# Batch 0 in four quarters of 256 tokens, the growth term of the keys as a rank-3 product, and a new order of weight pieces and LayerNorm tiles

### What does this kernel compute?

```
# per batch and channel, over the tokens t (w = -exp(..), u given), k = layernorm(x), v = ctx
no = max(o, u + kt);  A = exp(o - no);  E = exp(u + kt - no)
y  = (A * p + E * vt) / (A * q + E)
no2 = max(w + o, kt); p = exp(w+o-no2) * p + exp(kt-no2) * vt;  q = exp(w+o-no2) * q + exp(kt-no2)

x = x + tanh(g_xattn) * y
D = gelu(fp16(layernorm(x)) @ W0.T + bias0) -> fp16           # 1024 -> 4096
x = x + tanh(g_ffn) * fp16(D @ W1.T + bias1)                  # 4096 -> 1024
```

### Which lines change?

Batch 0 gets four pieces of 256 tokens (units 0 to 31); `FIRST`, the number of its units, goes from 24 to 32. `lessen_x`, `grow` and its load of 512 KB are gone. Instead max(w,0)*64 is split in three fp16 parts (six small GpSimd instructions), transposed on TensorE to three rows `wrows` and multiplied with a row of -t/64 (`trow`) as a product of rank 3 that begins the accumulation in the key bank. The keys are then added with a product of the normalised tile and the identity, in fp32, where a transpose stood before. `LAG` goes from 25 to 22. The tables of the batch are laid out anew: twelve units stand ahead of the early phase, the other twenty in ten pairs (`PAIR_SLOT`); the second LayerNorm is done two tiles at a time, at the slots of `TOKEN_SLOT` and `CHANNEL_SLOT`; GpSimd's list is ordered by unit (`LOW_BEFORE`), and so are SP's loads and stores. The tables `BY_PE`, `LOW_WITH` and `END_WITH` are empty: no low half is formed by TensorE.

```diff
-FIRST = 3 * CB
+FIRST = 4 * CB
-LAG = 25
+LAG = 22
+HEAD = 2 * LAG - NB
+AHEAD = 12
+PAIR_SLOT = (1, 9, 19, 23, 26, 30, 41, 44, 47, 53)
+TOKEN_SLOT = {2: 17, 3: 17, 4: 39, 5: 39, 6: 60, 7: 60}
+CHANNEL_SLOT = {2: 19, 3: 19, 4: 43, 5: 43, 6: 63, 7: 63}
+HIGH_WITH = ((), (0,), (1, 2), (3, 4), (5,), (6, 7, 8), (), (9,), (10, 11, 12), (), (), ())
+LOW_BEFORE = {1: (0, 1), 2: (2,), 3: (3,), 4: (4,), 5: (5,), 6: (6, 7), 8: (8,), 9: (9, 10), 10: (11,), 11: (12,),
+              12: (13, 14, 15), 14: (16, 17), 15: (18,), 16: (19, 20, 21), 17: (22,), 21: (23,), 22: (24,), 23:
...
+POWERS_FIRST = {10: ((0, 4),), 16: ((0, 6), (1, 2), (1, 3))}
...
-            def lessen_x(T):
-                row = xin[:, T % HT, :]
-                dve.wait_ge(xn_done, T + 1)
...
-                nc.vector.scalar_tensor_tensor(row, grow[:, :], negt[:, T % TILES:T % TILES + 1], row,
-                                               ALU.mult, ALU.add).then_inc(xn_ready, 1)
...
-                return nc.tensor.transpose(bank[:, P * j:P * (j + 1)], xin[:, T % HT, P * c:P * (c + 1)], ident[:, :])
+            def begin_keys(n):
...
+                nc.tensor.matmul(unit_banks(n)[0], wrows[:, P * c:P * (c + 1)], trow[:, off:off + w],
+                                 start=True, stop=False)
+            def key_piece(n, T):
+                c, j = n % CB, T % QT
+                return nc.tensor.matmul(unit_banks(n)[0][:, P * j:P * (j + 1)], xin[:, T % HT, P * c:P * (c + 1)],
+                                        ident[:, :], start=False, stop=(j == QT - 1))
...
+            for n in range(FIRST):
+                for i, T in POWERS_FIRST.get(n, ()):
+                    rstd_of(i, T)
+                for g in LOW_BEFORE.get(n, ()):
                     lo_piece(g)
+                for i, T in POWERS_BEFORE.get(n, ()):
+                    rstd_of(i, T)
                 residual(n)
```

More of the change, by code:

```diff
@@ L1012, in _ @@
                                            ALU.mult, ALU.add).then_inc(s_dve0, 1)
-            lessen_x(1)
-            dve.wait_ge(s_act0, 4)
-            for n in range(CB):
+            nc.vector.tensor_copy(wrows[:, HALF:], back[0:3, HT:, :].rearrange("p c t -> p (c t)"))\
+                .then_inc(wrows_ready, 1)
+            stats_x(2)
+            sums_x(3)
+            offset_x(2)
+            moments(0, 3)
+            dve.wait_ge(s_act0, 3)
+            unit(0)
+            offset_x(3)
+            for n in range(1, CB):
                 unit(n)
-            stats_x(2)
+            scan_part(CB)
             stats_x2(0)
@@ L1022, in _ @@
             moments(1, 1)
-            offset_x(2)
+            sum_part(CB)
             norm_x2(1)
-            stats_x(3)
-            offset_x(3)
-            lessen_x(2)
-            lessen_x(3)
+            last_part(CB)
+            for j in range(1, CB):
+                unit(CB + j)
+                if j in (1, 3):
+                    stats_x(HT + j // 2)
+                if j in (2, 4):
+                    offset_x(HT + j // 2 - 1)
+            stats_x(6)
+            stats_x2(2)
+            sums_x2(3)
+            norm_x2(2)
+            moments(1, 3)
+            offset_x(6)
+            offset_x2(3)
+            stats_x(7)
+            for j in range(CB):
+                unit(2 * CB + j)
+                if j == 0:
+                    offset_x(7)
+            stats_x2(4)
+            sums_x2(5)
+            offset_x2(4)
+            moments(1, 5)
+            norm_x2(5)
+            for j in range(CB):
+                unit(3 * CB + j)
+            stats_x2(6)
+            sums_x2(7)
+            offset_x2(6)
+            moments(1, 7)
+            norm_x2(7)
             for b in range(B):
@@ new lines, in form_low @@
+            def form_low(g):
+                pe.wait_ge(hi_done, g + 1)
+                if BY_PE.index(g):
+                    pe.wait_ge(low_ended, BY_PE.index(g))
+                else:
+                    pe.wait_ge(diag_done, 2)
+                staged = ring[ring_slot(g)[0]]
+                for h in range(2):
+                    nc.tensor.matmul(front[1][:, h, :], times, staged[:, HALF * h:HALF * (h + 1)],
+                                     start=True, stop=False)
+                    mm = nc.tensor.matmul(front[1][:, h, :], minus, half_of(g, 0, h), start=False, stop=True)
+                mm.then_inc(low_formed, 1)
```

524 lines of the change are left out of this document (264 added, 260 removed).

### What does the profiler show before the change?

The page is one execution under the profiler, slowest core; times in us unless marked ns, Lnnn a source line. Parts: engine busy times, 40 slices in busy tenths (PEclk is TensorE's granted clock), DMA queues, the critical chain, the costliest instruction groups (busy, mean ns, idle before and its releaser), DMA issues.

```text
span 1896.9 us, 21598 instructions
## 1 busy us (share of the span) xinstructions
PE 1821.1 (96%) x8920; PEld 880.9 (46%) x8920; DVE 861.1 (45%) x1028; ACT 579.5 (31%) x727; POOL 353.8 (19%) x374
## 2 busy tenths in 40 slices
PE   2879799999999999999999999999999999999999
PEld 0668444444444444444444444444444444444444
DVE  8859459897438777532216858732200000000000
ACT  6869246434414434211004434411001221200000
POOL 7746213555402212100001212100000000000000
PEclk9999899999999999999999999999999999999999
DMA  7786677877663533343364343324323211222330
GB/s 269 250 297 226 208 277 220 281 237 255 193 190 128 171 146 128 111 139 111 106 194 143 101 161 143 123 90 139 118 88 134 89 66 67 89 94 84 133 124 32
DMA packets 91149, 291.97 MB, mean 154 GB/s; under 512 B 13862, under 2 KB 26150, under 8 KB 83884
## 3 DMA queue, kind: packets, MB, share of 16 engines
q1 hardware_dynamic: 83132, 177.30, 28.4%
q10 hardware_dynamic: 7920, 113.30, 17.0%
HBM read 223.41 MB, written 67.16 MB: 153 GB/s over the span
## 4 chain that ended last, share of the span: by engine, by line
PE 78%; DVE 7%; issue 5%; POOL 5%; ACT 3%; DMA 1%; POOLq 0%; DVEq 0%; ACTq 0%
PE accs L1188 38%; PE accs L1166 37%; POOL W L589 2%; PE accs L1147 2%; POOL X L562 1%; DVE scans L946 1%; POOL DT L589 1%; DVE scans L929 1%; DVE scans L932 1%; DMA xin<-x_in 1%; DVE stats L821 1%; DMA stage<-w_in 1%; POOL scans L558 1%; PE front L1102 0%; POOL total L571 0%
## 5 line engine op out<-in xcount | busy, mean ns | idle before, releaser
L1188 PE MATMUL accs<-DT,W 128*128 128x512 f16 x4096 | 886.7, 379 | 0.0
L1166 PE MATMUL accs<-XT,W 128*128 128x512 f16 x3584 | 776.9, 380 | 1.6 <-ACT XT L699 1.6
L1188 PEld LDWEIGHTS accs<-DT,W 128*128 128x128 f16 x4096 | 400.7, 98 | 487.3 <-issue 6.8
L1166 PEld LDWEIGHTS accs<-XT,W 128*128 128x128 f16 x3584 | 351.2, 98 | 426.5 <-issue 3.3
L990 DVE SCALAR_TENSOR_TENSOR xo<-e,tg,xo 128x512 f32<-128x512 f16 x64 | 48.8, 765 | 632.5 <-ACT e L756 632.5
L748 ACT ACTIVATE DT<-accs,small 128x512 f16<-128x512 f32 x224 | 153.9, 687 | 491.6 <-PE accs L1166 491.1
L756 ACT ACTIVATE e<-accs,small 128x512 f16<-128x512 f32 x64 | 43.9, 686 | 655.9 <-PE accs L1188 655.9
L562 POOL TENSOR_TENSOR X<-X,scans 128x512 f32<-128x512 f32 (+1 forms) x72 | 93.6, 1300 | 469.5 <-DVE scans L949 467.6
L946 DVE RECIPROCAL scans<-front 128x512 f32<-128x512 f32 x48 | 160.8, 3350 | 0.0
L927 DVE SCALAR_TENSOR_TENSOR front<-front,tg,V 128x512 f32<-128x512 f32 (+1 forms) x72 | 48.5, 674 | 121.2 <-ACT front L683 121.2
L589 POOL TENSOR_TENSOR W<-stage,W 128x1024 f16<-128x1024 f32 x41 | 88.4, 2169 | 41.5 <-ACT stage L732 41.4
(11 more groups left out here) (103 smaller groups left out, 953.1 us busy)
## 6 DMA issues: line engine op xcount, KB each, us to landing
W<-parts_dram ACTq DMA_DIRECT2D x54, 2048.0 KB, 9.1
stage<-w_in SPq DMA_DIRECT2D x52, 512.0 KB, 5.5
parts_dram<-W SPq DMA_DIRECT2D x94, 256.0 KB, 5.4
xin<-x_in SPq DMA_DIRECT2D x32, 512.0 KB, 7.3
x_dram<-X SPq DMA_DIRECT2D x32, 512.0 KB, 4.0
xo<-x_dram SPq DMA_DIRECT2D x32, 512.0 KB, 4.3
out<-xo SPq DMA_DIRECT2D x32, 512.0 KB, 9.1
V<-vT_in SPq DMA_DIRECT2D x56, 256.0 KB, 5.4
```

The source lines that it names most:

```text
L1166: mm = nc.tensor.matmul(acc[m % BANKS], W[:, (nb // Q) % 2, part, nb % Q, P * c:P * (c + 1)], XT[:, c, HALF * half:HALF * (half + 1)], sta ...
L1188: mm = nc.tensor.matmul(acc[m % BANKS], W[:, s % 2, part, q, P * c:P * (c + 1)], DT[:, nb, HALF * half:HALF * (half + 1)], start=(nb == 0 ...
```

### What were the times without the change?

| what | value |
|---|---|
| timed runs, median (lowest to highest) | 1901.22 us (1901.09 to 1904.08) |
| profiled execution, and its span | 1898.66 us, 1896.9 us |
| TensorE busy | 1821.1 us (96%) |
| VectorE, ScalarE, GpSimd busy | 861.1, 579.5, 353.8 us |
| first group of the early phase starts | 56.31 us |
| first group of the steady phase starts | 217.61 us |
| mean granted TensorE clock | 0.993 of full speed |

### What did the forecast say?

TensorE bounds: steady phase full, only its start moves. Start 57.5 + early work 134.1 + waits 4.9 = 196.5 instead of 217.61; with 2.0 of clock, 1875.6, plus 2.6 for the median's scale: 1878 us, range 1872 to 1890.

### Did it help?

Faster: a run takes 1.1% less time than it did.

The changed kernel takes 1881.45 us (median of 4 runs, 1879.22 to 1881.90), against 1901.15 us before (4 runs, 1897.96 to 1904.08). The ratio is 0.9894, with a 95% interval of 0.9877 to 0.9912: about 20 us faster. Forecast were 1878 us and a range of 1872 to 1890. The profiled execution took 1881.45 us and spans 1879.6, 17.3 less than the one of before.

The account below looks back on a forecast made before the run.

Parts of the forecast that it names:

- keys of twenty units: Early phase, TensorE: per unit one 256-column product (0.109) and two fp32 pieces (0.23 each), 11.5 us; bounds 6.6 and 39.
- slow first groups: Opening of the early phase: first two groups at the low clock take 6.40 us instead of 3.5, adding 2.9.
- waits of TensorE: Early phase: waits around slots 17 to 21, plus 1.7 us for gelu and table loads, together 4.9 us.
- Rival 2: Early phase keys: fp32 pieces cost 0.44 each, forty add 8.4 us, time 1886; chance 0.08.
- So 2.0 go: Opening of the steady phase: TensorE arrives without long pauses, so the low clock of 0.50 disappears, saving 2.0 us.
- Rival 4: Steady phase: first parts or batch 1 units make TensorE wait, taking back 20 of 23 us, time 1900; chance 0.04.
- The waits before: Early phase of the old kernel: TensorE's waits of 3.00, 2.61 and 7.83 us are all hand-offs of the recurrence.
- Rival 1: Early phase: loads of weight pieces are the bound; hand-over to the steady phase 205.5, time 1887; chance 0.16.
- just in time: End of the early phase: first load of parts, 10.1 us, lands at about 195; 2 us late would cost 2.
- Rival 5: Early phase: many short pieces keep TensorE's clock low, 64 groups add 93 us, time near 1970; chance 0.04.
- Rival 3: Early phase: no waits, time 1873; cheap keys at their lower bound another 5 less; chance 0.06.
- VectorE is no longer the limit: Up to the steady phase: VectorE's work sums to 180 us, less than TensorE's 191.6.

Follow-up runs that it names:

- e5: Changed kernel with both operands of the growth product zero-padded from 3 to 128 rows; 1879.28 us, ratio 0.9890.
- e2: Changed kernel without the rank-3 growth product, fp32 key products kept; 1877.82 us, ratio 0.9874.
- e1: Changed kernel with batch 0 keys made by transposes and no growth product (growth term left out); 1875.86 us, ratio 0.9868.
- e4: Kernel before the change with `lessen_x` replaced by a copy of one column (growth term left out); 1895.65 us, ratio 0.9973.
- e7: Changed kernel with weight piece 12 moved from ahead of ScalarE's first normalisation to slot 0; 1881.63 us, ratio 0.9905.
- f3: Changed kernel with every high half of the weight pieces stored a second time, 8 MB more; 1885.28 us, ratio 0.9928.
- e6: Changed kernel with both growth products of a pair of units first, then its eight fp32 products; 1879.91 us, ratio 0.9900.
- e8: Changed kernel with the sums over channels of batch 1 one slot later in both halves; 1881.01 us, ratio 0.9901.
- e3: Changed kernel with the old growth term: `lessen_x` on VectorE, keys by transposes, `grow` loaded; 1883.53 us, ratio 0.9905.

### Why was the prediction right, and where it was not?

The direction, the mechanism (the early phase filled, everything behind it earlier) and the range were right. That the total came as close as it did is in part luck: a term that was too small and one that was too large offset each other, and the conversion to the scale of the runs hid more. By its own steps, in us of the span:

| step | forecast | measured | difference |
|---|---|---|---|
| start of the first group | 57.5 | 58.04 | +0.5 |
| keys of twenty units | 11.5 | 20 x 0.805 + 10 x 0.09 = 17.0 | +5.5 |
| groups, tiles back, channels | 119.7 | 119.7 | 0 |
| slow first groups | 2.9 | 2.1 | -0.8 |
| waits of TensorE | 4.9 | 2.0 | -2.9 |
| not assigned | 0 | 1.1 | +1.1 |
| steady phase | 1677.3 | 1679.6 | +2.3 |

- **The keys: the step that failed.** "Each is one product of 256 columns, a sixteenth of a group, 0.109". The product of 256 columns does cost 0.11, shown by e5; this one had three rows between blocks of 128, and that added 0.3 a unit. I had bounded the fp32 pieces from both sides and not this product, whose shape no row of before shows. The fp32 pieces were right (0.225 in e2). Rival 2 (fp32 pieces at 0.44) falls with that, though the units cost more.
- **The waits** were forecast too long because the two terms are not independent. Work that TensorE doesn't have becomes waiting: e1 takes some 12.6 us of key work away, and the early phase gets 5.2 shorter, while its waits grow from 2.0 to 7.7 us. The dearer keys used up part of my 4.9. The sum was 2.9 off, where the terms were 5.5 and 2.9 off with opposite signs.
- **"So 2.0 go"**, the low clock at the opening of the steady phase: it went, and nothing came of it. The earlier trace rows had the answer, a wait of 0.25 us for VectorE at the first sum over channels. A wait of 0.25 that ends on another engine means that its chain is the later one already; 2 us less on TensorE's way could only turn into 2 us more of that wait, here 2.36 with a low clock behind it. Rival 4 is right in its place and wrong in its size: it would have had to take 20 us.
- **The waits before** were read one short. The earlier trace rows has 2.61 ended by GpSimd's low half of a weight piece, so it is no hand-off of the recurrence, as I had it, and the wait of 2.21 for `lessen_x` at 134.86 (shown with e4) was left out.
- **The slow first groups** I put down to a low clock. The rows give only their length, 6.40 us for two before and 3.53 for the first after; the granted clock of these stretches is 1.00 in both traces, so what makes them slow stays open.
- **The start** came 1.7 later than before, for the reason given (e7), 0.5 more than forecast, which is within its scatter.
- **Rival 1** (pieces or transfers) falls: a load of a piece into `stage` took 5.4 us against 5.8, and f3 shows that more bytes hardly touch the early phase.
- **The first load of parts "just in time"**: in the changed kernel TensorE doesn't wait for it. With the hand-over 5.4 and 3.1 us sooner (e2, e6) it waits 0.71 and 1.59 us for loaded parts some 15 us into the steady phase: what is late next, and small.
- **Rival 5** (low clock) falls: the mean granted clock was 0.999, against 0.993. **Rival 3**, no waits, was near for the waits (2.0) and wrong for the keys.
- **"VectorE is no longer the limit"** holds for batch 0 only. For batch 1 it is the later one up to its variances, as the waits in e1 to e8 show.
- On the scale of the runs I added 2.6 us, by which the median of before lay above its profiled execution. The changed kernel's profiled execution lies at its median, so this term hid, by luck, 2.3 of the 5.8 us that the span was off.

### What carries over to other kernels?

Before you count a gain on the bounding engine, look for the shortest wait behind it that ends on another engine: 0.25 us there says that the other chain is next, and what waits for it has to move too (here by two slots; with the padded rows the time fell by 6 us more, and in single executions the move alone gave 5.0 of the span). Price a product by the shape of its weight block as well as its columns, and if the block has fewer rows than its neighbours, fill it up with zeros. And treat waits and work of the same engine as one sum: what you take from the one comes back in part in the other.

### What did the runs show of the hardware?

- A product with 3 or 64 rows between products of 128 rows costs 0.355 us instead of 0.11 and lengthens the group ahead by 0.1; its weight load doesn't start under the product ahead. Zeros up to 128 rows remove both.
- An fp32 product of 128 columns takes 0.225 us and shows as two records with two weight loads (e2); an fp32 transpose takes 0.11 and shows as one (e1).
- Behind waits of 1.97 (e2), 2.36 (changed kernel), 2.47 (e3), 2.82 (e1), 3.19 (f3) and 3.24 us (e5) at the same place of the steady phase the granted clock fell; behind 1.36 (e4, e6) and 2.57 (e7) it didn't. The length of the wait alone doesn't settle it.
